# Bulk transfers of the attention part issued by GpSimd, and query moves merged into three DMAs

### What does this kernel compute?

```python
# x (4, 512, 1024), ctx (4, 64, 1024); 16 heads of 96, 4 key/value heads
def attention(latents, context, Wq, Wk, Wv, Wo):
    hidden = concatenate([context, latents], axis=1)
    q, k, v = latents @ Wq.T, hidden @ Wk.T, hidden @ Wv.T     # 4 query heads share one k, v
    attn = softmax(q @ k.T / sqrt(96))
    return (attn @ v) @ Wo.T

def ffn(x, w_gate, w_up, w_down):                              # 1024 -> 2752 -> 1024
    h = silu(qlinear(x, w_gate)) * qlinear(x, w_up)            # qlinear: x and w rounded to 8-bit steps
    return qlinear(h, w_down)

x = x + attention(layernorm(x), ctx, Wq, Wk, Wv, Wo)
x = x + ffn(layernorm(x), w_gate, w_up, w_down)
```

### Which lines change?

The functions `stage`, `cache`, `query_w`, `out_w`, `keep`, `residual` and `store_x` move from SyncE's list to GpSimd's, with the same waits and the same estimated times, so that they are sorted among GpSimd's arithmetic. At the start, the two first loads of query weights and the three first stores of split weights come on GpSimd after its work on the first tokens. The first four loads of the value weights stay on SyncE. By the page of the profile these functions issue 44 loads of w_gu, 8 of w_dn, 11 of wqT and 8 of woT, 36 reloads of wq and 24 of wo, 44 stores of gu_q and 16 of dn_q, 12 stores of wq and 8 of wo, 4 loads and 8 stores of x_acc: 223 in all. A move of queries becomes three DMAs, each for both halves, in place of six.

```diff
+BY_POOL = ("stage", "cache", "query_w", "out_w", "keep", "residual", "store_x")
...
+    pool += [e for e in sp if e[1] in BY_POOL]
+    sp = [e for e in sp if e[1] not in BY_POOL]
     return [sorted(e, key=lambda x: x[0]) for e in (act, dve, pool, sp)]
...
         def move_q(b, kv):
 
             evacuated(sp, (b, ("Q", kv, QC - 1)))
+            q = q2[:, kv % 2, :, :, :, :].rearrange("p h t g i -> p (h t) g i")
             for c in range(QC):
-                for h in range(2):
-                    sp.dma_start(q2[32 * c:32 * c + 32, kv % 2, h, :, G - 1, :], q2[HD:P, kv % 2, h, :, c, :]).then_inc(
-                        q_moved, EV)
+                sp.dma_start(q[32 * c:32 * c + 32, :, G - 1, :], q[HD:P, :, c, :]).then_inc(q_moved, EV)
...
     def gpsimd(pool):
...
+        def query_w(n):
+
+            (_, (_, kv, c)), slot = QUERY_USES[n], n % 2
+            filled(pool, QUERY_USES[n - 2])
+            pool.wait_ge(wq_kept[slot], splits_before(n, slot) * EV)
+            pool.dma_start(wq2[:, slot, :, :], wq_c[kv, c]).then_inc(wq_in[slot], EV)
...
+        def keep(k):
...
+            pool.wait_ge(w_turned, k + 1)
+            pool.dma_start(dst.rearrange("(p m) e -> p (m e)", m=4), w_t[:, at:at + width]).then_inc(w_stored[k % 2], EV)
...
+        stage(PARTS_V)
+        stage(PARTS_V + 1)
+        pool.wait_ge(e_out, 1)
+        pool.dma_start(wq_c[0, 0], wq2[:, 0, :, :]).then_inc(wq_kept[0], EV)
+        cache(PARTS_V)
+        cache(PARTS_V + 1)
         for _, what, *a in POOL_ORDER:
             run[what](*a)
...
-                pe.wait_ge(q_moved, (b * KV + kv + 1) * 2 * QC * EV)
+                pe.wait_ge(q_moved, (b * KV + kv + 1) * QC * EV)
```

More of the change, by code:

```diff
@@ L735, in stage @@
         def stage(n):
[L737 to L789, removed]
+            sp.dma_start(split_from(n), wvT[:, n * QUARTER:(n + 1) * QUARTER]).then_inc(wv_in[n], EV)
         def tokens(b, t):
@@ L811, in context @@
                 ctx_in2_s if b is None and i else ctx_in_s, EV)
[L813 to L817, removed]
         def turn_p(b, j, t):
@@ L839, in move_k @@
                 sp.dma_start(k2[32 * c:32 * c + 32, :, G - 1, :], k2[HD:P, :, c, :]).then_inc(k_moved, EV)
[L841 to L846, removed]
         def first_gates(i):
@@ L856, in first_gates @@
                          gu_q[first:end].rearrange("u (i p) e -> p (u i) e", p=P)).then_inc(w_first_in, EV)
[L858 to L861, removed]
+        run = {"tokens": tokens, "turn_tokens": turn_tokens, "context": context, "turn_p": turn_p, "move_q": move_q, "move_k": move_k,
+               "first_gates": first_gates, **ffn["sync"](sp)}
         tokens(None, 0)
@@ L877, in sync @@
         turn_tokens(None, 2)
-        stage(PARTS_V)
         turn_tokens(None, 3)
[L880 to L883, removed]
         for _, what, *a in SP_ORDER:
@@ L895, in gpsimd, with stage @@
                                 fill=0.0, base=0, channel_multiplier=1).then_inc(consts, 1)
+        def stage(n):
+            kind, *a = STAGE[n][1]
+            freed(pool, n - 2)
+            if kind == "w":
+                q, u = UNIT[a[0]]
+                rows, cols = unit_shape(u)
+                src = (w_gu[q * 2 * QI + u * P:q * 2 * QI + u * P + rows, :] if u < GU
+                       else w_dn[q * DN * P + (u - GU) * P:q * DN * P + (u - GU + 1) * P, :])
+            elif kind == "q":
+                rows, cols, src = P, D, wqT[a[0], :, a[1] * D:(a[1] + 1) * D]
+            else:
+                rows, cols, src = P, HALF, woT[a[0], :, a[1] * HALF:(a[1] + 1) * HALF]
+            pool.dma_start(slot_of(n)[0:rows, 0:cols], src).then_inc(w_in_s[n % 2], EV)
@@ new lines, in cache @@
+        def cache(n):
+            kind, *a = STAGE[n][1]
+            freed(pool, n)
+            if kind == "q":
+                slot = (a[0] * QC + a[1]) % 2
+                pool.dma_start(wq_c[a[0], a[1]], wq2[:, slot, :, :]).then_inc(wq_kept[slot], EV)
+            else:
+                pool.dma_start(wo_c[a[0], a[1]], wo2[:, a[1], :, :]).then_inc(wo_kept[a[1]], EV)
+        def query_w(n):
[3 more added lines that the diff above has]
+            pool.dma_start(wq2[:, slot, :, :], wq_c[kv, c]).then_inc(wq_in[slot], EV)
@@ new lines, in out_w @@
+        def out_w(n):
+            _, kv, h = OUT_USES[n]
+            filled(pool, out_done(n - 2))
+            pool.wait_ge(wo_kept[h], KV * EV)
+            pool.dma_start(wo2[:, h, :, :], wo_c[kv, h]).then_inc(wo_in[h], EV)
+        def keep(k):
+            g, h = TURNS[k]
+            q, u = UNIT[g]
+            at, width = turned_to(k)
+            dst = gu_q[q * GU + u] if u < GU else dn_q[h, q * DN + (u - GU)]
+            pool.wait_ge(w_turned, k + 1)
+            pool.dma_start(dst.rearrange("(p m) e -> p (m e)", m=4), w_t[:, at:at + width]).then_inc(w_stored[k % 2], EV)
@@ new lines, in residual, with store_x @@
+        def residual(b):
+            pool.wait_ge(x2_out, b * 2 * EV)
+            pool.wait_ge(x_lo_s, TT)
+            pool.dma_start(x_acc[:], x[b * T:(b + 1) * T, :].rearrange("(p t) d -> p t d", p=P)).then_inc(acc_in, EV)
+        def store_x(b, h):
+            pool.wait_ge(acc_done, ADDED[b, ("WO", KV - 1, TT - 1, h)] + 1)
+            c = slice(h * 512, (h + 1) * 512)
+            pool.dma_start(x2[b * T:(b + 1) * T, c].rearrange("(p t) d -> p t d", p=P), x_acc[:, :, c]).then_inc(
+                x2_out, EV)
@@ L931, in out_halves @@
             nc.gpsimd.tensor_tensor(out_half(1), f, out_half(0), ALU.subtract).then_inc(o_lo_s, 1)
-        run = {"power": power, "out_halves": out_halves, "tokens_lo": tokens_lo, "context_lo": context_lo, "low": chances_lo,
+        run = {"stage": stage, "cache": cache, "query_w": query_w, "out_w": out_w, "keep": keep, "residual": residual, "store_x": store_x,
+               "power": power, "out_halves": out_halves, "tokens_lo": tokens_lo, "context_lo": context_lo, "low": chances_lo,
                **ffn["gpsimd"](pool)}
```

### What does the profiler show before the change?

One profiled execution on the slowest core, in us unless ns is written; L12 is line 12 of the kernel. 1 busy time (PEld: TensorE's weight loads), 2 busy tenths in 40 slices (PEclk: granted clock), 3 DMA queues, 4 the chain that ended last, 5 costly groups with the idle time before them and its releaser, 6 DMA issues.

```text
span 1561.0 us, 29307 instructions
## 1 busy us (share of the span) xinstructions
PE 1465.2 (94%) x10695; PEld 878.2 (56%) x10695; DVE 1129.6 (72%) x2081; ACT 675.1 (43%) x1358; POOL 534.5 (34%) x715
## 2 busy tenths in 40 slices
PE   6979989999998999989899899988899999999999
PEld 3656656766555766656576565655344444444444
DVE  5345875666686566768567676776599999999996
ACT  4356665655556555546555545653111111111111
POOL 3155764435457443436544344544000000000000
PEclk9999999999999999999999999999999999999999
DMA  8298999969999986999988799899963423333233
GB/s 268 63 255 193 264 241 199 228 150 249 274 273 222 195 193 136 215 292 249 216 195 185 196 284 283 183 265 229 316 151 86 111 75 87 100 86 100 76 76 101
DMA packets 492293, 295.07 MB, mean 189 GB/s; under 512 B 418141, under 2 KB 450449, under 8 KB 490513
## 3 DMA queue, kind: packets, MB, share of 16 engines
q1 hardware_dynamic: 492177, 293.53, 76.8%
HBM read 143.13 MB, written 46.69 MB: 122 GB/s over the span
## 4 chain that ended last, share of the span: by engine, by line
PE 69%; SPq 16%; DMA 5%; DVE 3%; issue 2%; POOL 2%; ACT 1%; DVEq 0%; ACTq 0%; POOLq 0%
PE ps_s L1629 18%; PE ps_g L952 10%; PE ps_g L953 10%; PE ps_g L954 10%; PE ps_g L1674 9%; SPq L824 8%; PE ps_s L1048 8%; SPq L831 3%; SPq L804 2%; PE ps_o L1064 2%; PE ps_o L1065 2%; PE ps_o L1067 2%; DMA xc<-x 1%; DMA xnT<-xh 1%; POOL p_nat L920 1%
## 5 line engine op out<-in xcount | busy, mean ns | idle before, releaser
L920 POOL TENSOR_TENSOR p_nat<-p_f,p_nat 128x512 f16<-128x512 f32 x256 | 305.1, 1192 | 386.7 <-ACT p_nat L1164 385.9
L1283 DVE TENSOR_REDUCE small<-ps_s 128x1 f32<-128x576 f32 x256 | 191.7, 749 | 215.1 <-PE ps_s L1048 214.6
L1153 ACT ACTIVATE p_f<-ps_s,small 128x576 f32<-128x576 f32 x256 | 189.4, 740 | 248.7 <-DVE small L1285 244.7
L1048 PE MATMUL ps_s<-k,q 96*128 96x288 f16 x1536 | 235.7, 290 | 50.7 <-ACT p_f L1153 31.2
L1629 PE MATMUL ps_s<-w_gu_sb,xT 128*128 128x512 bf16 (+1 forms) x1152 | 229.5, 360 | 8.1 <-DVE g_sb L1766 4.1
L1699 ACT ACTIVATE g_sb<-g_sb,sx 128x512 f32<-128x512 f32 (+1 forms) x128 | 74.5, 582 | 369.3 <-DVE g_sb L1766 326.5
L1048 PEld LDWEIGHTS ps_s<-k,q 96*128 96x128 f16 x1536 | 168.5, 114 | 103.9 <-ACT p_f L1153 36.8
L1164 ACT ACTIVATE p_nat<-p_f 128x576 f16<-128x576 f32 x256 | 174.8, 684 | 70.9 <-DMA pT<-p_nat 65.5
L1629 PEld LDWEIGHTS ps_s<-w_gu_sb,xT 128*128 128x128 bf16 x1152 | 113.0, 98 | 122.0 <-DVE g_sb L1766 8.6
L952 PE MATMUL ps_g<-xnT,wq 128*128 128x512 f16 x384 | 147.7, 385 | 9.7 <-DMA xnT<-xh 6.8
L952 PE MATMUL ps_g<-wo,o 128*128 128x512 f16 x384 | 149.9, 390 | 3.1 <-DVE x_acc L1355 1.9
(11 more groups left out here) (124 smaller groups left out, 2447.6 us busy)
## 6 DMA issues: line engine op xcount, KB each, us to landing
w_in<-w_gu SPq DMA_DIRECT2D x40, 512.0 KB, 4.5
wq<-wq_c SPq DMA_DIRECT2D x36, 512.0 KB, 4.7
wo<-wo_c SPq DMA_DIRECT2D x24, 768.0 KB, 5.7
gu_q<-w_t SPq DMA_DIRECT2D x44, 256.0 KB, 4.6
w_in<-w_dn SPq DMA_DIRECT2D x8, 1376.0 KB, 7.9
x_ln<-x SPq DMA_DIRECT2D x17, 512.0 KB, 3.6
x_acc<-x SPq DMA_DIRECT2D x4, 2048.0 KB, 8.8
x<-x_acc SPq DMA_DIRECT2D x8, 1024.0 KB, 8.1
```

Source lines behind the costliest of these rows:

```text
L920: nc.gpsimd.tensor_tensor(h[:, S + C:2 * S], f[:, 0:T], h[:, 0:T], ALU.subtract)
L1048: mm = nc.tensor.matmul(o[:, c * 512:c * 512 + S // 2], l, k2[0:HD, hl, kv, c * (S // 2):(c + 1) * (S // 2)], start=(i == 0), stop=(i == 2))
L1153: nc.scalar.activation(p_f[:, n % NF, :].rearrange("p (h c) -> p h c", h=2), scores(t), ACT.Exp, bias=neg_max[:, j % 2, t:t + 1], accum_ou ...
L1283: nc.vector.tensor_reduce(top, scores(t), AX.XY, ALU.max, negate=True).then_inc(mx_raw, 1)
```

### What were the times without the change?

| what | value |
|---|---|
| profiled execution, time / span | 1562.69 us / 1561.0 us |
| busy over the span: TensorE, VectorE, ScalarE, GpSimd | 94%, 72%, 43%, 34% |
| 60 to 330 us: TensorE busy, GpSimd busy | 246.55, 143.72 us |
| 330 to 600 us: TensorE busy, GpSimd busy | 259.17, 135.59 us |
| 600 to 870 us: TensorE busy, GpSimd busy | 255.26, 131.43 us |
| 870 to 1140 us: TensorE busy, GpSimd busy | 242.78, 103.39 us |
| busy share of the DMA engines in these four stretches | 0.91, 0.94, 0.91, 1.01 |

### Faster or slower?

The kernel now needs 6.2% more time.

The changed kernel took 1670.96 us, median of four runs between 1654.33 and 1681.13 us, where the kernel before took 1568.96 us, median of four. The ratio is 1.0615, with a 95% interval from 1.0537 to 1.0693: about 96 us slower by the ratio, 102 us by the medians. One of the four, 1681.13 us, is a slow run, which the ratio leaves out. The profiled execution took 1669.45 us, with a span of 1667.7 us.

A forecast was written before the change was run, and what follows sets the result against it. TensorE was taken as busy most of the time up to about 1,140 us, so gains come only from its gaps: 1,568.7 - 25 + 7, about 1,551 us, between 1,518 and 1,592 us.

The forecast's parts named there:

- The transposes come forward once the bulk issues leave SyncE's queue: On SyncE's queue: about 223 bulk issues, some 120 us, leave, bringing back about 25 of 57.5 us of TensorE's waits.
- An issue might cost GpSimd 1.46 us: On GpSimd: if each of 223 issues costs 1.16 + 0.30 us, they add 326 us and it is busy 78%.
- 7 us would be given back: On GpSimd: each moved issue and the wait ahead of it hold up a subtraction behind it; 7 us allowed as loss.
- The way to the other side: GpSimd's in-order queue delays p_nat; TensorE's wait for p_f doubles, 31 us more, about 1,600 us; slower overall had chance 0.35.
- Fewer moves of queries save time: On SyncE's queue: 48 of the 96 small moves go, bringing moves forward; counted within the 25 us.
- The gaps from which the prediction started: TensorE's gaps between 60 and 1,140 us, taken as 77 us by the table, the only place a gain could come from.

### Why was the prediction wrong?

The main cause: the bulk transfers now run in a second queue beside the transposes on the same DMA engines, which were 0.91 to 1.01 busy in the attention part before, and a transpose of the chances (the exponentials of the scores, in the buffers p_nat) takes longer beside them: 7.00 us from issue to landing in place of 5.02 us, in the mean of 256. That bulk transfers issued after a transpose slow it by taking turns on the engines is the reading that fits the runs below; no run shows the order of packets. The buffers p_nat come back later for that (ScalarE's wait for them rose from 65.5 to 163.4 us), then p_f, which ScalarE writes next, and TensorE's wait for p_f rose from 31.2 to 77.8 us.

- **The transposes come forward once the bulk issues leave SyncE's queue, worth 25 us.** This is the step that failed. The queue was not relieved: SyncE's issues up to the last transpose of the chances took 790 us before and 807 us after, as the transposes' own issues grew from 507 to 665 us. SyncE did come sooner, by 0.4 us in the mean (3.07 to 2.68 us from the subtraction to the issue), but the subtraction began 0.4 us later, and the transposes then took 2.0 us longer. The prediction charged a transfer to the queue that issues it, and not to the engines that move it. With fewer bytes in the moved transfers (69 in place of 130 MB) and all their issues and waits left on GpSimd, the changed kernel took 1544.8 us and the kernel before, with the same cut, 1525.7 us: 19 us between them where it had been 102. With the transfers on ScalarE's queue in place of GpSimd's, the transposes took 6.34 us, 1.3 of the 2.0 us more, so it is the second queue, and not GpSimd, that counts for most; that kernel took 1658.3 us, with ScalarE's own waits for buffers in it.
- **The sign that was passed over.** The table of the profile before has the DMA engines at 0.91 to 1.01 in every stretch of the attention part, and transposes with up to 5.4 us in the issue alone. Such issues depend on how full the engines are: with fewer bytes on SyncE's queue the same 256 took 428 us in place of 507. With all transfers in SyncE's queue, two later ones took a transpose from 4.7 to 5.3 us, and from a queue of their own from 5.0 to 7.9 us.
- **An issue might cost GpSimd 1.46 us, and 7 us would be given back.** An issue cost 0.58 us, 129 us in all, and GpSimd was busy for 56% of 60 to 1,140 us and not for 78%. With only the waits and a stand-in of about 0.58 us at all these places on GpSimd, and the transfers left on SyncE, the kernel took 1572.9 against 1570.9 us, a ratio of 1.0021. The 7 us were more than enough, and small beside the loss.
- **The way to the other side: GpSimd becomes the in-order queue that p_nat waits for, about 1,600 us.** The direction was right and the mechanism wrong. The wait for p_f did more than double, but from the transposes. In the run with stand-ins the subtractions started 0.5 us later than before, and TensorE's wait for p_f stayed at 30.9 us.
- **Fewer moves of queries save time.** Right: alone they took 1556.4 us, a ratio of 0.9912. The changed kernel loses that too: its moves share SyncE's queue with the slowed transposes, and TensorE's wait for them rose from 19.5 to 30.7 us.

The gaps from which the prediction started add up to 76 us by its table, and not to 77, which changes nothing.

Not all of the loss goes through the transposes of the chances. Up to the end of the attention part TensorE's idle time rose by 87 us, and its busy time by some 23 us (1,071.6 us to 1,250 us, against 1,048.5 us to 1,140 us). Of the 87 us, 47 are the wait for p_f, 11 that for the moves and 5 a wait for landings of the transposes themselves. Some 14 are waits that hang on other transfers: for the running sum x_acc, which GpSimd now loads (10.4 us after 1.9), and for the first feed-forward weights (9.8 us after 4.0). Another 9 lie at the start: there the two loads of query weights are issued on GpSimd just before the second transpose of the first tokens, which landed after 13.99 us in place of 6.71 us, and TensorE waited 8.6 us for it where it waited for none. With these two loads left on SyncE and the rest on ScalarE, it landed after 7.08 us.

The busy time went with the clock. TensorE's granted clock was 0.94 in the stretches between 60 and 1,140 us, where it had been 0.95 to 0.99; in the rows of the trace it stands at one of two levels, 1.2 or 2.4 GHz, and up to the end of the attention part it was at the lower one for 157 us, where it had been 68 us. That time is longer where TensorE idles more: 37 us with 70 us idle in the kernel before with fewer bytes, 68 with 92 in the kernel before, 157 with 178 in the changed one. This fits a clock that follows the gaps, though no run changed one without the other.

The Trainium skill, in "DMA: Bandwidth & Descriptors", section "Issuing engines are not separate DMA queues", says that DMAs of all issuing engines run on the same 16 engines and interleave, and that issuing from several saves issue time alone. The traces agree with the first: the interleaving shows as 7.00 against 5.02 us for a transpose. The saved issue time they show only in part: the moved issues left SyncE, but its issues together took 807 us in place of 790. The same page, section "SWDGE vs HWDGE vs iDMA", has each DMA engine take its internal queues in turn; the later transfers that slow a transpose far more from another queue than from its own fit that, though no run here shows the order of single packets.

### What carries over to other kernels?

Before transfers are moved to another engine's queue, read the busy share of the DMA engines where they run: here, at 0.91 to 1.01, a second queue added no bandwidth, and the small, urgent transposes took 2 us longer beside it. Ask of every transfer which one must land first, and try those that may wait in the same queue behind it first. When a change joins two parts, time them apart: here one part gained 0.9%, and the other lost about 7% by the ratio of the two times.

### What was not expected of the hardware?

For the same 293.53 MB, the packets of the dynamic queues took 76.8% of 16 engines' span of 1561.0 us before, 1,199 us, and 53.2% + 26.4% of 1667.7 us after, 1,327 us. Packets of 256 and 512 bytes, all of them in SyncE's queue and the transposes' among them, went from 24.6 to 27.6 ns in the mean, with the median at 18 ns in both: some wait longer, and most don't. A moved DMA issue cost about as much on GpSimd (0.58 us in the mean of 223) as on SyncE before (0.62 us), and the move of 64 KB as much issue time as that of 32 KB (median 615 and 602 ns).
